# Attention beside a ternary feed-forward: the front without products of zeros, a later second flip, and a last group halved by queries

### What does this kernel compute?

```python
xn = layernorm(x)                                    # 32 x 256 x 128, float32
# attention: the queries are also the keys and the values
q = xn @ wq.T + bq                                   # reshaped to 16 heads x 32 x 256 x 8
attn = softmax(q @ q.T / sqrt(128))                  # 256 x 256 for each block
out = (attn @ q).reshape(32, 256, 128) @ wu.T + bu
# feed-forward: weights are -1, 0 or 1, one scale per output
h = silu(xn @ w1.T * s1) * (xn @ w2.T * s2)          # 128 -> 512
h = gelu(h @ h1.T * sh1)                             # 512 -> 512
h = gelu(h @ h2.T * sh2)                             # 512 -> 512
x + out + h @ w3.T * s3                              # 512 -> 128
```

### What does the change do?

- TensorE's 18 products of zeros (14 ahead of the first flip, 4 behind it) and the memset that they read are gone.
- The second tile is normalised by VectorE alone, its last two pieces behind the first gate. TensorE flips it behind the third up unit, where it did so behind the first. VectorE makes the first tile's low part ahead of the second pair of the second tile's statistics, and GpSimd rounds the up weights earlier.
- In the attention the scores are issued ahead of other work of TensorE, and VectorE's outputs and turns come in another order.
- The last group's exponentials, weighted values and transpose are cut by queries in place of heads: the first 128 queries, then the last 128. The last piece's outputs go to banks 4 and 5.

```diff
@@ gpsimd
             round_up(0)
+            round_up(1)
             power(1, 0)
+            round_up(2)
             power(1, 1)
-            round_up(1)
-            round_up(2)
@@ vector
-            dve.memset(mid_lo[:, 0, 0].bitcast(F32), 0.0).then_inc(sem["zeros_set"], 1)
+            def turn_last():
+                to = o_tok[:, (SUBS - 1) % 2].rearrange("p (part x) -> p part x", part=2)
+                dve.wait_ge(sem["pv_done"], GROUPS)
+                nc.vector.transpose(to[:, 0], bank[:, 4, 0:POS]).then_inc(sem["half_turned"], 1)
+                dve.wait_ge(sem["pv_done"], GROUPS + 1)
+                both = bank[:, 4:6, POS:2 * POS].rearrange("p h (j x t) -> p j h x t", x=HALVES, t=BLOCK_TOK)[:, :, :, 0]
+                dve.wait_ge(sem["half_turned"], 1)
+                nc.vector.transpose(to[:, 1], both).then_inc(sem["o_turned"], 1)
...
             variance(1, 0)
+            xn_low(0)
             variance(1, 1)
-            negate_means(1)
-            xn_low(0)
             normalise(1, (0, 1))
             for k in range(UNITS):
                 gate(k)
                 if k == 0:
+                    normalise(1, (2, 3))
+                if k == 2:
                     xn_low(1)
...
-            for s in range(1, SUBS - 2):
-                turn_outputs(s)
...
+            turn_outputs(1)
+            features_out(1)
+            add_attention(1)
+            turn(6)
+            turn_outputs(2)
+            features_out(2)
+            turn_outputs(3)
+            add_attention(2)
...
@@ scalar
+            def last_exponents(part):
+                act.wait_ge(sem["scores_done"], 2 * GROUPS)
+                act.wait_ge(sem["pv_done"], GROUPS - E_RING)
+                asked = slice(part * P, (part + 1) * P)
+                to = probs[:, (GROUPS - 1) % E_RING].rearrange("p h g (c n) -> p (h g) c n", c=CHUNKS)[:, :, :, asked]
+                nc.scalar.activation(to, bank[:, 0:QUADS].rearrange("p g (c n) -> p g c n", c=CHUNKS)[:, :, :, asked],
+                                     ACT.Exp, bias=mem["shift"][:, 0:1], scale=SCORE_SCALE).then_inc(sem["exp_done"], 1)
...
             xn_high(0)
-            centre_other_half(1)
-            scale_last_half(1)
             for k in range(UNITS):
                 silu(k)
-                if k == 0:
+                if k == 2:
                     xn_high(1)
@@ tensor
+            def last_weighted_values(part):
+                s, h, n = SUBS - 1, HALVES - 1, GROUPS - 1
+                pe.wait_ge(sem["exp_done"], 2 * n + part + 1)
+                for c in range(CHUNKS):
+                    for g in range(QUADS):
+                        rows = slice(g * QUAD, (g + 1) * QUAD)
+                        to = (bank[rows, 4, 0:POS], bank[rows, 5, POS:2 * POS])[part].rearrange("p (j x t) -> p j x t", x=HALVES, t=BLOCK_TOK)
+                        last = nc.tensor.matmul(to[:, :, 1 - part], v_all[:, s, HALVES * g + h, c * HD:c * HD + QUAD],
+                                                probs[:, n % E_RING, g // 2, g % 2, c * POS + part * P:c * POS + (part + 1) * P],
+                                                start=(c == 0), stop=(c == CHUNKS - 1))
+                last.then_inc(sem["pv_done"], 1)
+            def next_scores(n):
+                pe.wait_ge(sem["exp_done"], 2 * n - 1)
+                scores(n, (0, 1))
-            pe.wait_ge(sem["zeros_set"], 1)
-            warm_up(WARM_UPS, bank[:, 3])
             pe.wait_ge(sem["small_a_loaded"], 16)
             flip_inputs(0)
-            warm_up(4, bank[:, 3])
             for k in range(UNITS):
                 up(k)
-                if k == 0:
+                if k == 2:
                     flip_inputs(1)
...
             down(1)
+            next_scores(5)
             flip_outputs(0)
-            pe.wait_ge(sem["exp_done"], 9)
-            scores(5, (0, 1))
             weighted_values(2)
+            next_scores(6)
             project(0)
             weighted_values(3)
-            for n in range(6, GROUPS - 1):
...
+            next_scores(7)
+            weighted_values(4)
+            flip_outputs(1)
+            next_scores(8)
...
-            weighted_values(GROUPS - 1)
+            last_weighted_values(0)
+            last_weighted_values(1)
             flip_outputs(SUBS - 2)
             flip_outputs(SUBS - 1)
```

More of the change, by code:

```diff
@@ L72 @@
 SCORE_SLOTS = 3
-WARM_UPS = 14
 RING = 4
@@ L100, in fast @@
     hidden_out = (mid_hi, mid_lo), (up_hi, up_lo)
-    zeros, minus_mean = mid_lo[:, 0, 0], mem["var_eps"][:, 0]
     spare = probs[:, E_RING - 1, 0].rearrange("p g (u t) -> p (g u) t", u=1)
@@ L138, in sub_bank, with output_bank @@
         return bank[:, 6 + s % 2]
+    def output_bank(s):
+        return bank[:, 4] if s == SUBS - 1 else sub_bank(s)
     def flip_area(s):
-        return sub_bank(s)[:, P:2 * P]
+        return output_bank(s)[:, P:2 * P]
     def project_area(s):
-        return sub_bank(s)[:, 2 * P:3 * P]
+        return output_bank(s)[:, 2 * P:3 * P]
     with nc.Block() as block:
@@ L309, in variance @@
                                         ).then_inc(sem["var_ready"], 1)
-            def negate_means(u):
-                dve.wait_ge(sem["rstd_ready"], PAIRS * u)
-                nc.vector.tensor_scalar(minus_mean, mem["moments"][:, u, :, 0], -1.0, None, ALU.mult).then_inc(sem["negated"], 1)
             def normalise(u, pieces):
@@ L429, in turn @@
                                     src.unsqueeze(3).broadcast_to([P, NJ, 2, 2, HD])).then_inc(sem["turned"], 1)
-            def turn_outputs(s):
-                dve.wait_ge(sem["pv_done"], HALVES * (s + 1))
-                nc.vector.transpose(o_tok[:, s % 2], sub_bank(s)).then_inc(sem["o_turned"], 1)
+            def turn_last():
[6 more added lines that the diff above has]
+                nc.vector.transpose(to[:, 1], both).then_inc(sem["o_turned"], 1)
+            def turn_outputs(s):
+                if s == SUBS - 1:
+                    turn_last()
+                else:
+                    dve.wait_ge(sem["pv_done"], HALVES * (s + 1))
+                    nc.vector.transpose(o_tok[:, s % 2], sub_bank(s)).then_inc(sem["o_turned"], 1)
                 by_head = o_tok[:, s % 2].rearrange("p (j v) -> p j v", v=QUAD)
@@ L517, in _ @@
             add_attention(0)
-            for s in range(1, SUBS - 2):
-                turn_outputs(s)
[L520 to L528, removed]
+            turn_outputs(1)
[6 more added lines that the diff above has]
+            add_attention(2)
+            read_worst()
+            features_out(3)
+            turn(7)
+            add_attention(3)
+            turn_outputs(4)
+            features_out(4)
+            add_attention(4)
+            raise_flag()
+            turn_outputs(5)
+            features_out(5)
+            add_attention(5)
+            flag = general["flagged"](dve)
             turn_outputs(SUBS - 2)
-            flag = general["flagged"](dve)
             ahead = dve.mark_branch_hint_location()
@@ L550, in scale_other_half @@
                     act.wait_ge(sem["centred"], s // 2 + 1)
[L551 to L563, removed]
                     nc.scalar.activation(xn_nat[:, u, s], xn_nat[:, u, s], ACT.Copy, scale=mem["rstd"][:, u, s:s + 1]).then_inc(sem["normed_act"], 1)
@@ L664, in _ @@
             load_table(ACT.Exp)
-            for n in range(BURST, GROUPS):
+            for n in range(BURST, GROUPS - 1):
                 for half in range(2):
                     exponents(n, half)
+            last_exponents(0)
+            last_exponents(1)
             general["scalar"](act)
@@ L672, in _ @@
         def _(pe):
-            def warm_up(times, to):
-                for _ in range(times):
-                    nc.tensor.matmul(to, zeros[:, 0:P], zeros, start=True, stop=True)
             def flip_inputs(u):
-                for s in (0, 1, 2, 3) if u == 0 else (0, 2, 1, 3):
+                for s in range(SUB):
                     if u == 0:
@@ L683, in flip_inputs @@
                     else:
-                        pe.wait_ge(sem[("normed", "normed_act")[s // 2]], 2 + s % 2 + 1)
+                        pe.wait_ge(sem["normed"], 2 + s + 1)
                     last = nc.tensor.transpose(sub_bank(u)[:, s * P:(s + 1) * P], xn_nat[:, u, s], mem["ident"])
@@ L804, in weighted_values @@
                         pe.wait_ge(sem["ff_added"], TILES)
-                    else:
+                    elif s < SUBS - 1:
                         pe.wait_ge(sem["attention_added"], s - 1)
@@ L809, in weighted_values @@
                         rows = slice(g * QUAD, (g + 1) * QUAD)
-                        out = sub_bank(s)[rows].rearrange("p (j t) -> p j t", j=NJ)[:, :, h * BLOCK_TOK:(h + 1) * BLOCK_TOK]
+                        out = output_bank(s)[rows].rearrange("p (j t) -> p j t", j=NJ)[:, :, h * BLOCK_TOK:(h + 1) * BLOCK_TOK]
```

(42 more changed lines are left out.)

### Where does the old version spend its time?

The page is one execution under the profiler, slowest core; times in us unless marked ns, Lnnn a source line. Parts: engine busy times, 40 slices in busy tenths (PEclk is TensorE's granted clock), DMA queues, the critical chain, the costliest instruction groups (busy, mean ns, idle before and its releaser), DMA issues.

```text
span 90.5 us, 1710 instructions; the slowest of 8 cores (89.7 to 90.5 us)
## 1 busy us (share of the span) xinstructions
PE 81.7 (90%) x630; PEld 55.4 (61%) x630; DVE 65.2 (72%) x134; ACT 69.4 (77%) x95; POOL 26.1 (29%) x41
## 2 busy tenths in 40 slices
PE   3999799999999999999999998989999988999430
PEld 3775577688888886776788654745445444554210
DVE  2098696898579789979999995396882796455640
ACT  6014889999997975589799599994999999996000
POOL 7055779400738986020008920000000000000000
PEclk9999999999999999999999999999999999999995
DMA  1989899400005209495514083003223007202020
GB/s 53 231 180 257 282 352 315 188 0 0 4 7 168 67 18 253 47 264 59 54 71 168 0 320 143 0 0 141 98 110 122 7 0 264 83 0 69 7 62 11
DMA packets 13357, 10.13 MB, mean 112 GB/s; under 512 B 8736, under 2 KB 10912, under 8 KB 13088
## 3 DMA queue, kind: packets, MB, share of 16 engines
q1 hardware_dynamic: 13344, 9.97, 38.0%
HBM read 4.73 MB, written 1.05 MB: 64 GB/s over the span
## 4 chain that ended last, share of the span: by engine, by line
PE 59%; ACT 16%; DVE 11%; DMA 4%; issue 3%; POOL 2%; ACTq 0%; DVEq 0%
PE bank L744 33%; ACT probs L624 14%; PE bank L712 8%; PE bank L811 7%; DMA rows<-in_x 4%; PE bank L789 3%; PE bank L758 2%; PE bank L696 2%; POOL rstd L228 2%; DVE hf L434 2%; DVE stats L303 1%; PE bank L823 1%; ACT L544 1%; DVE rows L425 1%; PE bank L818 1%
## 5 line engine op out<-in xcount | busy, mean ns | idle before, releaser
L624 ACT ACTIVATE probs<-bank,shift 128x1024 f32<-128x1024 f32 x32 | 32.6, 1125 | 2.0 <-PE bank L789 2.0
L811 PE MATMUL bank<-probs,v_all 128*32 128x256 f32 x256 | 16.9, 384 | 1.0 <-DVE y_sum L456 0.4
L744 PE MATMUL bank<-mid_hi,w_hi 128*128 128x512 f32 x32 | 12.9, 404 | 0.0
L744 PE MATMUL bank<-up_hi,w_hi 128*128 128x512 f32 x32 | 12.7, 398 | 0.0
L744 PE MATMUL bank<-mid_lo,w_hi 128*128 128x512 f32 x32 | 12.5, 391 | 0.0
L744 PE MATMUL bank<-up_lo,w_hi 128*128 128x512 f32 x32 | 12.5, 390 | 0.0
L811 PEld LDWEIGHTS bank<-probs,v_all 128*32 128x32 f32 x256 | 7.1, 109 | 6.4 <-issue 1.4
L240 POOL CAST up_hi<-hf 128x512 fp32r<-128x512 f32 x7 | 5.2, 774 | 12.0 <-ACT hf L604 12.0
L676 PE MATMUL bank<-mid_lo 128*128 128x512 f32 x18 | 6.9, 549 | 1.5 <-DVE mid_lo L296 1.5
L425 DVE STREAM_TRANSPOSE rows<-q_parts 128x512 f32<-128x512 f32 x7 | 8.0, 1137 | 0.0
L434 DVE STREAM_TRANSPOSE hf<-bank 128x512 f32<-128x512 f32 x8 | 5.7, 711 | 3.0 <-PE bank L811 3.0
(11 more groups left out here) (82 smaller groups left out, 137.9 us busy)
## 6 DMA issues: line engine op xcount, KB each, us to landing
raw<-in_weights SPq DMA_DIRECT2D x2, 1024.0 KB, 9.4
mid_hi<-rows SPq DMA_DIRECT2D x4, 512.0 KB, 3.2
xn_lo<-rows SPq DMA_DIRECT2D x2, 512.0 KB, 4.4
rows<-in_x SPq DMA_DIRECT2D x2, 256.0 KB, 3.7
raw<-in_weights SPq DMA_DIRECT2D x2, 256.0 KB, 8.1
y_sum<-in_xT SPq DMA_DIRECT2D x1, 512.0 KB, 8.7
kept_queries<-q_full SPq DMA_DIRECT2D x2, 256.0 KB, 2.8
xn_hi<-rows SPq DMA_DIRECT2D x1, 512.0 KB, 3.2
```

The source lines that it names most:

```text
L624: nc.scalar.activation(probs[:, n % E_RING, half].rearrange("p g m -> p (g m)"), score_slot(2 * n + half).rearrange("p g n -> p (g n)"), A ...
L744: last = nc.tensor.matmul(hidden_bank(n), w_hi[:, at + i * HID:at + i * HID + P], h[:, u, i], start=(i == 0 and part == 0), stop=(i == KB ...
L811: last = nc.tensor.matmul(out, v_all[:, s, HALVES * g + h, c * HD:c * HD + QUAD], probs[:, n % E_RING, g // 2, g % 2, c * POS:(c + 1) * PO ...
```

### How fast was the old version?

| what | us |
|---|---|
| median of 3 runs (lowest, highest) | 92.16 (91.69, 92.27) |
| the profiled execution's own time | 92.27 |
| span of its slowest core (all cores 89.7 to 90.5) | 90.5 |
| busy: TensorE products / weight loads | 81.7 / 55.4 |
| busy: ScalarE / VectorE / GpSimd | 69.4 / 65.2 / 26.1 |

### What was expected?

TensorE bounds up to the attention, ScalarE and TensorE nearly level in it, one dependent chain at the end. 92.16 + 1.2 - 0.9 - 0.85 = 91.6 us, put at 91.4 for the new order; range 90.3 to 92.7.

### Faster or slower?

New time over old: 1.0175, so slower.

The changed kernel takes 93.88 us (median of 4 runs, 93.11 to 94.15) against 92.04 us before on the same chip: the ratio is 1.0175 with a 95% interval of 1.0114 to 1.0237. It is slower by 1.8%, and outside the range that was predicted. Its profiled execution took 93.11 us with a span of 91.2 us on core 7.

What follows compares the result with a forecast made beforehand.

Steps and rivals of the forecast that it cites:

- The attention: Attention: scores issued ahead of weighted values close ScalarE's 1.20 us hole, but TensorE can't give all back: -0.9 us.
- the end: Behind the last exponential: halving by queries leaves half the products and transpose there, -0.5 and -0.35 us, or -0.85.
- another 0.2 us: VectorE and TensorE: their new order may save a little more, so 91.4 us was said after a sum of 91.6.
- That TensorE would be slow at first: Front: without zeros, TensorE slow about five us from the flips, some 10 products at 0.41 instead of 0.24, +1.7 us.
- The front's price: Front: slow products +1.7 us, about 0.5 given back, so +1.2 us, which the hidden layers carry on.
- gave back 0.5 us: Front: inputs' low part made some 0.6 us earlier; the first unit had waited for it, giving back about 0.5 us.
- The way to slower that was named: Front slow through five units, +2.7 us, attention gains nothing, tail's 0.85 stays: 94.0 us; slower by over 1%: chance 0.17.

### Why was the prediction wrong?

The prediction was 91.4 us with a range of 90.3 to 92.7; the kernel took 93.88 us against 92.04 before. The main cause is the removal of the products of zeros. Taken out of the kernel before with nothing else changed, they made it 2.6%, or 2.4 us, slower (94.81 against 92.26 us); put back into the changed kernel, they turned it from 1.8% slower into 0.4% faster than before (91.92 against 92.26 us).

Two parts of the sum were off, by about as much. The attention and the end were to save 0.9 and 0.85 us, 1.75 us together, and another 0.2 us was hoped for; with these two parts changed and the front left as it was, the kernel took 91.41 against 92.26 us, which is 0.8 us saved. The front was to cost 1.2 us. The whole change cost 1.6 us (0.0175 x 92.04), so, if the parts add up, the front cost 2.4 us: about 2.0 us by the missing zeros (the ratio was 1.0175 without them and 0.9955 with them) and 0.4 us by the rest of the front (0.9955 against 0.9913).

**That TensorE would be slow at first: right.** With nothing to do until the flips near 7 us, it ran the up products, the feed-forward's first, at 0.43 us each, the 1.2 GHz level, until 10.7 to 13.1 us by core, and at 0.23 us, the 2.4 GHz level, from then on. With the zeros put back and running from 1.5 us on, the up products took 0.23 us each from the third pair up to the second flip (9.30 to 9.76 us for two). The Trainium skill says in "TensorE: Matmul & The Clock Gate", section "What's actually happening", that the array runs at 1.2 GHz when it has been idle and at 2.4 GHz when it has been busy. The trace agrees: two products took 0.85 us at 10.61 us and 0.46 us at 13.11 us on one core. The Trainium skill's same page warns in the section "Seeing it yourself" that the clock's events in a trace can't be fully trusted. The granted clock in this trace agrees with that: it read 1.00 in both stretches.

**The front's price (all up to the first hidden product): the step that failed.** For the slow start the prediction took 10 products at 0.41 instead of 0.24 us, +1.7 us, and gave back 0.5 us, because the inputs' low part is made 0.6 us earlier, for +1.2 us. From the landing of the inputs to the first hidden product the median core took 15.07 us instead of 13.44, which is +1.63 us. So the slow products had about the size that was given them, and nothing was given back. With TensorE fast, the first low product does come 0.6 us earlier (5.0 us after the landing instead of 5.6 us, core 4); slow, it waits behind the two high products, which take 0.98 us themselves, and starts at 5.5 us.

**One core's sum for the slowest of eight: the second miss.** The moment at which TensorE gets faster differs by core: six products were slow on one core, and ten or more on another. The front, from the landing of the inputs to the first hidden product, took 14.46 to 15.45 us, a spread of 1.0 us, against 13.35 to 13.98 us before, and the slowest core sets the time. On two cores the last keys also landed after 4.4 and 4.9 us rather than 3.1 us, and cost one of them another 0.8 us of the exponentials' time (30.30 instead of 29.50 us). Why they landed late stays open. On the profiled execution the terms close: the slowest core's first hidden product came 1.52 us later than that of before, the exponentials and the end took 0.29 and 0.57 us less, in sum +0.66 us, and the span grew by 0.7 us. That execution took 93.11 us; the others took 93.77 to 94.15 us. That late fronts and late keys met on one core there is my reading of the spread, and wasn't shown.

**The attention: a third of what was forecast, and a mis-sized term too.** Scores issued ahead of the weighted values were to bring 0.9 us. They closed ScalarE's hole of 1.20 us, but at one place two groups of weighted values now stand ahead of the scores, which opened a hole of 0.75 us; the exponentials took 29.50 us instead of 29.79, -0.3 us. With the new order of the attention alone, in the kernel before, it was 29.47 us.

**The end: two thirds of what was forecast, and for other reasons.** The halved last group was to bring 0.5 us by its products and 0.35 us by its transpose. The products behind the last exponential fell by 0.85 us (they ended 0.31 us behind it instead of 1.16 us). The transposes lost 0.3 us: two of 0.46 us followed one another where one took 0.73 us. The first half's could not run early, as TensorE came to the first half's products 0.6 us after its exponentials were done (83.84 against 83.2 us), and VectorE was at the outputs of the piece before until these products ended, near 84.5 us. From the last exponential to the last sum it was 3.60 instead of 4.17 us. What the prediction left out is VectorE's read of the flag that says whether the general program must run; the change had moved it ahead of the seventh piece's outputs. The last group's halves alone, put into the kernel before without that move, kept 4.17 us and took 92.32 us; with it they gave 3.75 us and 91.88 us, and with the new order too 3.59 us.

The way to slower that was named (slow through five units, +2.7 us, nothing gained in the attention, 94.0 us) met the measured time by its sum and not by its steps, which was luck: TensorE was slow for 6 to 11 products, one and a half to nearly three units of four, and the attention and the end saved 0.8 us. Nor is its 2.7 us what the prediction's own price gives: five units are 20 products, 3.4 us at 0.17 us each, or 2.9 us less the 0.5 us.

### What carries over to other kernels?

Ask of products that compute nothing what rate they give to those that follow, and read that rate from the starts of equal products, since a busy share of 100% and a granted clock of 1.00 stood beside half the rate here. Where eight cores run and the slowest counts, take the latest core of a stage that varies, not the mean. A split at the end pays only if the first half is made early and the engine that takes it is free when it comes, so look at what stands ahead of it in both engines' lists, a register read included.

### What was not expected of the hardware?

- The granted clock in the profile was 1.00 in a stretch in which 512 columns took 0.43 us, and 1.00 in one in which they took 0.23 us.
- Zeros as data were enough to bring TensorE to the fast rate: with them, the third pair of up products took 0.23 us each (9.30 to 9.76 us for two, on one core); without them the same products took 0.43 us. On a core where all 14 ran at 0.43 us they also held back the first flip, to 3.67 us after the landing of the inputs instead of 2.82 us.
- On VectorE a register read that the profile doesn't list as busy held the next instruction for 0.4 us; with the read moved ahead of other work the wait was gone.
- The last transfer of 512 KB between two buffers of a core, that of the last keys, landed after 3.1 to 3.2 us on all cores of the six kernels with zeros, and after 4.9 and 5.2 us on core 4 of the two kernels without; why is open. Other transfers of that size took up to 5.4 us with zeros too.
